# Softmax left undivided until after the weighted sums, in a perceiver block on one core

### Which function is being tuned?

```python
query = split_heads(q @ w_q.T + b_q)      # q = layernorm(x), x is (16, 64, 512)
key   = split_heads(k @ w_k.T + b_k)      # k = v = ctx, (16, 1601, 512)
value = split_heads(v @ w_v.T + b_v)
scores = einsum('bhqd,bhkd->bhqk', query, key) / sqrt(32)
scores = where(mask == 0, -1e9, scores)
attn = softmax(scores, axis=-1)
x = einsum('bhqk,bhkd->bhqd', attn, value)
...   # then x @ w_o.T + b_o, a self-attention over 64 rows, and a quantised FFN
```

### Which lines change?

The division by the row sum leaves `normalise`, which goes altogether. The turn now waits for the exponentials themselves. Before the weighted sums, four matmuls multiply the row sums, each broadcast over 32 columns, with the unit matrix, which puts the sum of each row along the free axis of a 32-partition strip in PSUM bank 2. VectorE takes the reciprocal of those 128x128 numbers, multiplies the weighted sums by it, and adds the bias.

```diff
 def turn(i):
-    pe.wait_ge(prob_ready, per_batch(b, 8, 4 * s + i + 1))
+    pe.wait_ge(exp_done, per_batch(b, 8, 4 * s + i + 1))
...
+def spread_sums():
+    for e in ("act", "dve"):
+        pe.wait_ge(laid[e], per_batch(b, 16, 8 * (s + 1)))
+    for i in range(4):
+        mm = pe.matmul(PS[DK * i:DK * i + DK, SUM_BANK, 0:P], rsum[:, i:i + 1].to_broadcast([P, DK]),
+                       ident[:, :], start=True, stop=True)
+    mm.then_inc(sums_spread, 1)
...
 if s == 0:
     fill(10)
     fill(11)
+spread_sums()
 weigh(0)
 weigh(1)
...
-def normalise(i):
-    dve.wait_ge(exp_done, per_batch(b, 8, 4 * s + i + 1))
-    dve.reciprocal(rinv[:, i:i + 1], rsum[:, i:i + 1]).then_inc(rinv_ready, 1)
-    dve.wait_ge(rinv_ready, per_batch(b, 8, 4 * s + i + 1))
-    dve.tensor_scalar(prob[i][:, 0:S2W], prob[i][:, 0:S2W], rinv[:, i:i + 1], None, ALU.mult).then_inc(prob_ready, 1)
+def invert_sums():
+    dve.wait_ge(sums_spread, per_batch(b, 2, s + 1))
+    dve.reciprocal(inv_rep[:, :, :], PS[:, SUM_BANK, 0:P].rearrange("p (h n) -> p h n", h=HG)).then_inc(
+        inv_ready, 1)

 def take_outputs_of():
     dve.wait_ge(pv_done, per_batch(b, 2 * HG, HG * (s + 1) + 1))
+    dve.wait_ge(inv_ready, per_batch(b, 2, s + 1))
+    dve.tensor_tensor(out_now[:, :, :], PS[:, OB, 0:P].rearrange("p (h n) -> p h n", h=HG),
+                      inv_rep[:, :, :], ALU.mult).then_inc(scaled, 1)
+    dve.wait_ge(scaled, per_batch(b, 2, s + 1))
     for h in range(HG):
         g = HG * s + h
-        dve.tensor_scalar(featT[:, g, bass.ds(b * S, S)], PS[:, OB, S * h:S * h + S],
+        dve.tensor_scalar(featT[:, g, bass.ds(b * S, S)], out_now[:, h, :],
                           bv_col[:, g:g + 1], None, ALU.add).then_inc(o_taken, 1)
...
 # VectorE's list: every normalise(i) goes; behind the last lay, ahead of empty(9) and split 0 in the first phase:
 lay("dve", dve, b, s, 3)
+invert_sums()
 if s == 0:
     empty(9)
```

More of the change, by code:

```diff
@@ L177, in build @@
         nmax = one.put("nmax", [P, 4, SB])
-        rsum, rinv = (one.put(n, [P, 4]) for n in ("rsum", "rinv"))
+        rsum = one.put("rsum", [P, 4])
         bk_col, bv_col, bq_col, bq_neg = (one.put(n, [P, G]) for n in ("bk_col", "bv_col", "bq_col", "bq_neg"))
@@ L185, in build @@
         after_turns = turns_at + 5 * held
+        behind = Area(after_turns)
+        inv_rep, out_now = (behind.put(n, [P, HG, S]) for n in ("inv_rep", "out_now"))
         pre = Area(turns_at, after_turns)
@@ L279, in build @@
         exp_done = sem("exp_done")
-        rinv_ready = sem("rinv_ready")
-        prob_ready = sem("prob_ready")
+        sums_spread = sem("sums_spread")
+        inv_ready = sem("inv_ready")
+        scaled = sem("scaled")
         turned = sem("turned")
@@ L289, in build @@
         OB = 3
+        SUM_BANK = 2
         PRE_FILLS = [("x", t, 0) for t in range(RT)] + [("q", g, h) for g in range(G) for h in range(2)]
@@ L410, in turn @@
                                 mm.then_inc(turned, 1)
-            def weigh(h):
[L414 to L421, removed]
+            def spread_sums():
[5 more added lines that the diff above has]
+                mm.then_inc(sums_spread, 1)
+            def weigh(h):
+                if h == 0 and s == 0:
+                    for phase, chunks in ((-1, EARLY_V[-2:]), (0, LATE_V[-2:])):
+                        for m in range(NF[phase]):
+                            if FILLS[phase][m][0] == "v" and FILLS[phase][m][2] in chunks:
+                                pe.wait_ge(*emptied_count(b, phase, m))
                 g = HG * s + h
@@ L584, in dve_phase @@
                 cap(n)
-            normalise(0)
             if tiles and s == 1:
@@ L588, in dve_phase @@
             empty(5)
[L589 to L596, removed]
+            lay("dve", dve, b, s, 0)
             if more:
```

### What did one profiled run look like?

The page is one execution under the profiler, slowest core; times in us unless marked ns, Lnnn a source line. Parts: engine busy times, 40 slices in busy tenths (PEclk is TensorE's granted clock), DMA queues, the critical chain, the costliest instruction groups (busy, mean ns, idle before and its releaser), DMA issues.

```text
span 2016.0 us, 44662 instructions
## 1 busy us (share of the span) xinstructions
PE 1874.5 (93%) x19831; PEld 1364.5 (68%) x19842; DVE 1039.5 (52%) x2465; ACT 745.6 (37%) x1123; POOL 60.4 (3%) x98
## 2 busy tenths in 40 slices
PE   5999999999999999999999999999999978986888
PEld 4677777777777777777777777777777755554444
DVE  5254545454545454545454545454545445366876
ACT  3143434343434343434343434342434232454233
POOL 0000000000000000000000000000000005022000
PEclk8999999999999999999999999999999989998999
DMA  5020202020202020101010101010101032620000
GB/s 186 0 67 2 66 2 66 1 67 1 67 3 66 2 67 4 64 22 47 16 52 22 46 22 46 22 46 22 46 22 46 2 142 106 136 117 1 0 16 27
DMA packets 58000, 88.45 MB, mean 44 GB/s; under 512 B 19024, under 2 KB 35408, under 8 KB 56400
## 3 DMA queue, kind: packets, MB, share of 16 engines
q1 hardware_dynamic: 57808, 85.59, 13.4%
HBM read 81.39 MB, written 4.19 MB: 42 GB/s over the span
## 4 chain that ended last, share of the span: by engine, by line
PE 79%; DVE 11%; ACT 6%; issue 3%; DMA 0%; POOL 0%; ACTq 0%; DVEq 0%; POOLq 0%
PE PS L336 19%; PE PS L337 17%; PE PS L338 16%; PE PS L749 5%; PE PS L390 5%; PE PS L426 5%; PE PS L407 5%; ACT prob L513 3%; PE PS L779 2%; DVE c_lo L493 2%; DVE probT L457 2%; DVE prob L574 2%; PE PS L869 1%; PE PS L1415 1%; ACT kT L471 1%
## 5 line engine op out<-in xcount | busy, mean ns | idle before, releaser
L336 PE MATMUL PS<-c_hi,wk_hi 128*128 128x512 f32 (+2 forms) x1024 | 373.2, 364 | 19.8 <-DVE c_lo L493 12.3
L337 PE MATMUL PS<-c_lo,wk_hi 128*128 128x512 f32 (+2 forms) x1024 | 357.6, 349 | 0.0
L338 PE MATMUL PS<-c_hi,wk_lo 128*128 128x512 f32 (+2 forms) x1024 | 354.1, 346 | 3.7 <-issue 3.7
L336 PE MATMUL PS<-wv_hi,c_hi 128*128 128x512 f32 (+1 forms) x832 | 342.3, 411 | 0.3 <-issue 0.3
L337 PE MATMUL PS<-wv_lo,c_hi 128*128 128x512 f32 (+1 forms) x832 | 330.0, 397 | 0.0
L338 PE MATMUL PS<-wv_hi,c_lo 128*128 128x512 f32 (+1 forms) x832 | 326.0, 392 | 0.0
L471 ACT ACTIVATE kT<-PS,bk_col 128x512 f32<-128x512 f32 (+1 forms) x192 | 120.3, 627 | 498.0 <-PE PS L338 498.0
L566 DVE CUSTOM_DVE_ANT_0 prob<-PS,nmask,nmax 128x402 f32<-128x402 f32 x384 | 221.0, 632 | 155.9 <-issue 155.9
L336 PEld LDWEIGHTS PS<-c_hi,wk_hi 128*128 128x128 f32 x1024 | 195.1, 190 | 124.4 <-issue 83.4
L513 ACT ACTIVATE prob<-prob,nmax 128x1608 f32<-128x1608 f32 x128 | 208.8, 1634 | 14.6 <-DVE nmax L566 14.6
L338 PEld LDWEIGHTS PS<-c_hi,wk_lo 128*128 128x128 f32 x1024 | 195.3, 191 | 23.1
(11 more groups left out here) (160 smaller groups left out, 1767.8 us busy)
## 6 DMA issues: line engine op xcount, KB each, us to landing
c_raw<-in_ctx SPq DMA_DIRECT2D x32, 1024.0 KB, 5.3
c_raw<-in_ctx SPq DMA_DIRECT2D x16, 644.0 KB, 4.3
c_raw<-in_ctx SPq DMA_DIRECT2D x16, 512.0 KB, 4.1
raw<-in_w_gate SPq DMA_DIRECT2D x1, 4096.0 KB, 12.2
raw<-in_w_up SPq DMA_DIRECT2D x1, 4096.0 KB, 17.7
raw<-in_w_down SPq DMA_DIRECT2D x1, 4096.0 KB, 12.7
x_n<-in_x SPq DMA_DIRECT2D x1, 2048.0 KB, 11.0
x_res<-in_x SPq DMA_DIRECT2D x1, 2048.0 KB, 8.4
```

What stands on the lines that cost most here:

```text
L336: pe.matmul(psum, lh, rh, start=(i == 0), stop=False)
L337: pe.matmul(psum, lh, rl, start=False, stop=False)
L338: last = pe.matmul(psum, ll, rh, start=False, stop=(i == n - 1))
```

### What were the times without the change?

| | |
|---|---|
| time, median of 3 | 2018.16 us (2017.89 to 2021.95) |
| the profiled execution | 2017.91 us, its span 2016.0 us |
| granted TensorE clock, mean | 0.978 |
| TensorE products busy | 1874.5 us (93%) |
| VectorE busy | 1039.5 us (52%) |
| ScalarE busy | 745.6 us (37%) |
| chain that ended last | TensorE 79%, VectorE 11%, ScalarE 6%, issue 3% |
| `normalise`, the multiplication, 128 times | 135.3 us on VectorE, 1057 ns each |
| TensorE, turning (L407) | 133.8 us busy, 29.0 us idle before |

### What happened to the run time?

About level: a run takes 0.5% more time than it did.

The kernel became slower: 2029.09 us, median of 7 runs (2022.77 to 2034.48), against 2018.97 us for the kernel before (median of 7, 2014.4 to 2021.95). The ratio is 1.005, with a 95% interval of 1.0032 to 1.0068. The profiled execution is the fastest of the seven, with a span of 2020.9 us and a mean granted clock of 0.982.

The account below looks back on a forecast made before the run. The prediction took TensorE to bound the kernel, with the gaps that count in each batch's second phase. Removing 28 us (17 + 7.5 + 5, less 1) and adding 6.4 nets 21.6, so 1996.5 us, predicted as 1997, range 1989 to 2010.

Parts of the forecast that it names:

- The step that failed: First phase: VectorE's reciprocal ahead of an emptying and a split waits for TensorE; counted as nothing, fills covering the next scores.
- The slower case named in the prediction: First phases: VectorE empties its bank and splits late, TensorE waits 2 us more per batch; 2038 us; slower 0.08.
- The saving: TensorE's gaps in the second phases: 17 + 7.5 + 5, less 1 for the last batch, 28 us removed.
- the waits for the divided block: First turn of each second phase: 0.88 us wait, 17.1 us over the span, counted as 17 us removed.
- the split behind it: Fill behind the second phase's first turn: idle for low halves begun behind the first division; about 7.5 of 7.8 us go.
- the turned copies: Second phase's third turn, its copy behind a division: 5 of 12.0 us of waits counted as removed.
- 1 that the last batch keeps: Last batch, where no fills cover anything: 1 us of the removed waits expected to stay.
- The added matmuls: Four 128-column matmuls, 32 times on TensorE: 0.12 us per phase, estimated 0.2 with the change of operands, 6.4 us added.
- 21.6 forecast: Whole kernel: net gain of 28 - 6.4 = 21.6 us, so 1996.5 us; faster 0.86.

### Why was the prediction wrong?

**The main cause.** The change puts VectorE's reciprocal of the spread sums ahead of a copy out of PSUM, that of a slice of values (fill 9), in the first phase of each batch. The reciprocal can't start before TensorE has spread the sums, and TensorE spreads them right before the weighted sums. The first weighted sum waits for that copy, so 1.72 us of idle time appeared in every first phase, 27.5 us in 16 times, and took back what the removed division had saved. With nothing but the reciprocal moved, from ahead of the copy to right ahead of its use, the kernel took 2004.25 us in place of 2029.09; with the reciprocal left and the copy given to ScalarE, it took 2004.3 us.

**The step that failed.** The prediction saw that the reciprocal stands ahead of an emptying and a split in the first phase and waits for TensorE there, and then counted nothing, since fills stand between the weighted sums and the next scores. That looked only at what comes behind the weighted sums. The emptied data are read by the weighted sums themselves: the waits at the head of the weighted sums (`weigh`), which the change keeps for the first phase, name slices of values that they are about to read, and that of fill 9 is among them. In the kernel before, that copy came 2.7 us before the weighted sums.

**The slower case named in the prediction.** It had VectorE held up in every first phase so that TensorE waits 2 us more per batch: the right engine and nearly the right size (1.72 us). It named the late emptying too, but for the bank and the next tile's split, not because the weighted sums read what is emptied. The run with the copy on ScalarE kept the late split, 5.39 us of VectorE's idle time included, and no loss by it shows. The prediction gave a slower kernel 8 chances in 100.

**The saving was right.** It was put at 28 us: 17 for the waits for the divided block, 7.5 for the split behind it, 5 for the turned copies, less 1 that the last batch keeps. With the division left out and nothing added, the kernel took 1988.79 us, 27.9 below the 2016.69 of the kernel before on that chip. The terms hold too, by the two traces: the wait for the divided block went from 17.1 us to 2.6 us for the exponentials of the last batch, where 1 us had been expected to stay; the idle time ahead of the fill from 7.8 us to 0.3; the waits for turned copies from 12.0 us to 6.7, of which 3.2 are now put down to ScalarE's copies. That is 27.3 us.

**The added matmuls were under-sized.** For the four matmuls that spread the row sums the prediction took 0.12 us per phase from the weighted sums' rate, 15 ns a record, and allowed 0.2. The trace shows eight records for four matmuls (and 208 for the 13 x 4 x 2 = 104 of the weighted sums), so the same rate gives 8 x 2 x 15 ns = 0.24 us, which is what the spread measures: 7.7 us in 32 phases instead of 6.4. Yet the kernel with the reciprocal moved took 2004.25 us and the one without any division 1988.79: 15.5 us for all that is added, so that even without the wait 12.4 us were won on that chip and not the 21.6 forecast. The rest of the 15.5 us is only partly accounted for. TensorE's idle time called issue within the weighted sums was 22.8 us without the spread and 29.9 and 27.3 us in the two kernels that have it without the wait, so 4.5 to 7.1 us more. The granted clock differed as well: on average over the runs 0.977 and 0.976 in these two kernels, 0.978 without the division. An estimate that lets all the time scale with the clock (span times granted clock, medians 1955, 1955 and 1943 us) puts the distance at 12 us in place of 15.5. No run shows whether the lower clock comes from the change.

What the issue time is can be read in part from the transfers of the instruction queue. In the five traces together TensorE has 85 such idle stretches within the weighted sums, 0.2 to 3.1 us each, and every one of them ends 1.2 to 1.7 us after a 16 KB transfer of instructions has landed; of moments picked at random between 110 and 1670 us about 7% stand 1.0 to 1.8 us behind such a landing. So TensorE probably waited there for its instructions. No run changed the instructions to test it, and why there is more of it with the spread stays open.

**The ledger of the two traces.** This compares the kernel before with the change as it was made. Gone on TensorE: 17.1 us for the divided block, of which 2.6 us remain as a wait for the exponentials; 12.0 us for the turned copies, of which 3.7 + 3.2 us remain; 7.8 us ahead of the fill: 27.4 us. New: 27.5 us for the copy of values, 7.7 us of spreading, 26.1 - 21.2 = 4.9 us of issue: 40.1 us. The difference, 12.7 us, stands beside 10.1 us between the medians and 4.9 us between the two profiled spans. The ledger leaves out what the change doesn't touch and what still differs between the two executions: 3.5 us less issue ahead of a projection's product, 1.5 us less wait for GpSimd in a later step, and the clock, granted at 0.978 before and 0.982 after. Between 642 and 645 us, for one, the kernel before was granted 0.50, the lower of the two levels, and products of 322 columns started 0.27 us apart in place of 0.15; the kernel after had 1.00 from 100 to 1600 us.

### What carries over to other kernels?

When an instruction that waits for another engine is put into an engine's list, go through what stands behind it in that list and ask who reads each result first, above all whether it is the very engine that is waited for. An engine half idle in the profile is not free at every place of its list: here 106 us less work on VectorE came with a slower kernel, until one instruction was moved. Here the late consumer (the reciprocal, needed only when the weighted sums are done) did better right ahead of its use: 2004.25 us in place of 2029.09.

### What did the runs show of the hardware?

The reciprocal of 128x128 numbers out of PSUM took 957 ns, against 292 ns for the multiplication of the same shape, out of PSUM and SBUF; on 128x1 out of SBUF it had taken 158 ns in the kernel before. The groups of instructions (line, operation, count, busy us, mean ns, idle time before them), the first two of the kernel after, the last of the kernel before:

```profile
L583 DVE RECIPROCAL inv_rep<-PS 128x128 f32<-128x128 f32 x32 | 30.6, 957 | 125.6 <-PE PS L421 125.6
L589 DVE TENSOR_TENSOR out_now<-PS,inv_rep 128x128 f32<-128x128 f32 x32 | 9.3, 292 | 76.3 <-PE PS L436 76.3
...
L572 DVE RECIPROCAL rinv<-rsum 128x1 f32<-128x1 f32 x128 | 20.2, 158 | 115.1 <-ACT prob L513 115.0
```

The prediction had no price for the reciprocal. It lay on the way to the copy, 0.96 us beside a wait of 1.72 us, and nothing waited for it where it ran beside the weighted sums.

The Trainium skill, "VectorE: DVE Perf Modes", section "First, the fixed hardware budget", says that the reciprocal is an iterative division with a repeat count of 8. The trace agrees in direction only: the reciprocal is 3.3 times as long as the multiplication (957 / 292).
